# Attention scores from two float32r pieces, even and odd heads in two 64-row tiles of the TensorE array

## What was changed

q and k are kept as two float32r pieces in place of three bfloat16 ones, so that three products of pieces stand in 48 rows and the two pieces of the maximum in two more. Even heads use rows 0 to 49, odd heads rows 64 to 113. Each step's two units are now of an even and an odd head. Both do their first 512 keys, then come two transposed matmuls, then both do their last 512 keys, then the other two transposed ones. Ones are set once at the start.

```diff
-PARTS = 3
-Q_PARTS = (0, 0, 0, 1, 1, 2)
-K_PARTS = (0, 1, 2, 0, 1, 0)
+PARTS = 2
+Q_PARTS = (0, 0, 1)
+K_PARTS = (0, 1, 0)
 ROWS = len(Q_PARTS) * DH
+ROW_TILE = 64
+HPS = HG // 2
...
-        self.q_stack = sb("q_stack", [P, 4, HG, HQ], BF16)
-        self.k_stack = sb("k_stack", [P, 2, HG, S], BF16)
+        self.q_stack = sb("q_stack", [P, 4, HPS, HQ], F32R)
+        self.k_stack = sb("k_stack", [P, 2, HPS, S], F32R)
...
# projection, VectorE (ScalarE's take_middle is gone as well)
-                dve.tensor_tensor(rests[i][r, 0:blocks[i], :], in_psum(i), parts[i][r, 0, 0:blocks[i], :],
-                                  ALU.subtract).then_inc(rest[i], 1)
-                dve.wait_ge(middle[i], c + 1)
-                dve.tensor_tensor(parts[i][r, 2, 0:blocks[i], :], rests[i][r, 0:blocks[i], :],
-                                  parts[i][r, 1, 0:blocks[i], :], ALU.subtract).then_inc(low[i], 1)
+                dve.tensor_tensor(parts[i][r, 1, 0:blocks[i], :], in_psum(i),
+                                  parts[i][r, 0, 0:blocks[i], :].bitcast(F32), ALU.subtract).then_inc(low[i], 1)
...
# attention, TensorE
+            def unit_half(J, unit, index, slot, half_r, kh):
+                side, pair, t = unit // SIDE, unit // QT % HPS, unit % QT
+                if kh == 0:
+                    ge(pe, item_done, index - 1)
...
+                rows = slice(side * ROW_TILE, side * ROW_TILE + ROWS)
+                ins = pe.matmul(m.psum[:, S_BANK + 2 * slot + kh, :],
+                                m.q_stack[rows, half_r % 4, pair, t * P:(t + 1) * P],
+                                m.k_stack[rows, half_r // 2 % 2, pair, kh * 512:(kh + 1) * 512],
+                                start=True, stop=True)
+                if kh == 1:
+                    ins.then_inc(item_full, 1)
...
+                rows = slice(h % 2 * ROW_TILE, h % 2 * ROW_TILE + ROWS + PARTS)
                 pe.matmul(m.psum[:, ST_BANK + i % ST_BANKS, :],
-                          m.k_stack[0:ROWS + PARTS, r // 2 % 2, h, s * P:(s + 1) * P],
-                          m.q_stack[0:ROWS + PARTS, r % 4, h, :], start=True, stop=True).then_inc(st_full, 1)
+                          m.k_stack[rows, r // 2 % 2, h // 2, s * P:(s + 1) * P],
+                          m.q_stack[rows, r % 4, h // 2, :], start=True, stop=True).then_inc(st_full, 1)
...
-                    for pair in range(2):
+                    for kh in range(2):
+                        for side in range(2):
+                            if units:
+                                _, _, unit, index, slot = units[side]
+                                unit_half(J, unit, index, slot, half_r, kh)
                         if on:
-                            st(J, r, s, 2 * pair)
-                            st(J, r, s, 2 * pair + 1)
-                        if units:
-                            _, kind, unit, index, slot = units[pair]
-                            item(J, r, kind, unit, index, slot, half_r)
...
# attention, VectorE, the max item
                         chain.then(dve.tensor_copy(max_parts[:, par, 0, :], row))
-                        ins = dve.tensor_tensor(max_rest[:, :], row, max_parts[:, par, 0, :], ALU.subtract)
-                        ins.then_inc(item_done, 1)
-                        dve.wait_ge(item_done, index + 1)
-                        chain.then(dve.tensor_copy(max_parts[:, par, 1, :], max_rest[:, :]))
-                        dve.tensor_tensor(max_parts[:, par, 2, :], max_rest[:, :], max_parts[:, par, 1, :],
-                                          ALU.subtract).then_inc(parts_ready, 1)
+                        dve.tensor_tensor(max_parts[:, par, 1, :], row, max_parts[:, par, 0, :].bitcast(F32),
+                                          ALU.subtract).then_inc(item_done, 1)
```

More of the change, by code:

```diff
@@ L27 @@
 U32 = mybir.dt.uint32
+F32R = mybir.dt.float32r
 ALU = mybir.AluOpType
@@ L192, in _ @@
             dve.memset(m.ones[:, :], 1.0)
+            dve.memset(m.k_stack[32:64, :, :, :].bitcast(F32), 1.0)
+        @block.gpsimd
+        def _(pool):
+            pool.memset(m.k_stack[96:128, :, :, :].bitcast(F32), 1.0)
 def load_x(sp, m, io, c, semaphore):
@@ L233, in of_group @@
         b, hg = g // (GROUPS // B), g % (GROUPS // B)
-        return dram[bass.ds(b, 1), :, bass.ds(hg * GF, GF), :].rearrange("o s (h d) t -> d (o s) h t", h=HG)
+        return dram[bass.ds(b, 1), :, bass.ds(hg * GF, GF), :].rearrange("o s (i j d) t -> d (o s) j i t", i=HPS, j=2)
     def load_q(self, sp, J, r):
         slot, qh = r % 4, r % 2
[L239 to L242, removed]
+        src = self.of_group(self.q_dram, 2 * J + r // 2)[:, :, :, :, qh * HQ:(qh + 1) * HQ]
+        for side in range(2):
+            for j, part in enumerate(Q_PARTS):
+                at = side * ROW_TILE + j * DH
+                sp.dma_start(self.m.q_stack[at:at + DH, slot, :, :].bitcast(F32),
+                             src[:, part, side, :, :]).then_inc(self.q_loaded[slot], 16)
     def load_k(self, sp, J, r):
@@ L251, in load_k @@
             src = self.of_group(self.k_dram, 2 * J + r)
[L252 to L256, removed]
+        for side in range(2):
+            for j, part in enumerate(K_PARTS):
+                if self.shared:
+                    one = src[:, part, :, :].to_broadcast([DH, HPS, S])
+                else:
+                    one = src[:, part, side, :, :]
+                at = side * ROW_TILE + j * DH
+                sp.dma_start(self.m.k_stack[at:at + DH, slot, :, :].bitcast(F32), one).then_inc(self.k_loaded[slot], 16)
 def dft_views(m):
@@ L285, in projection @@
     high = [sem("q_high"), sem("k_high")]
-    rest = [sem("q_rest"), sem("k_rest")]
-    middle = [sem("q_middle"), sem("k_middle")]
     low = [sem("q_low"), sem("k_low")]
@@ L300, in projection @@
     xt = [cut(i * W, W).rearrange("p (c t) -> p c t", c=KC) for i in range(2)]
-    rests = [cut((2 + i) * W, W).rearrange("p (c t) -> p c t", c=KC) for i in range(2)]
-    parts = [cut(4 * W + i * W * PARTS // 2, W * PARTS // 2).bitcast(BF16).rearrange(
+    parts = [cut((2 + i * PARTS) * W, W * PARTS).bitcast(F32R).rearrange(
         "p (s c t) -> p s c t", s=PARTS, c=KC) for i in range(2)]
@@ L331, in body @@
                     sp.dma_start(dst.rearrange("o s r t -> r (o s) t"),
-                                 parts[i][0:KR, :, 0, :]).then_inc(stored[i], 16)
+                                 parts[i][0:KR, :, 0, :].bitcast(F32)).then_inc(stored[i], 16)
                 else:
                     sp.dma_start(dst.rearrange("o s (c r) t -> r (o s c) t", r=P),
-                                 parts[i][:, :, :, :].rearrange("p s c t -> p (s c) t")).then_inc(stored[i], 16)
+                                 parts[i][:, :, :, :].rearrange("p s c t -> p (s c) t").bitcast(F32)).then_inc(stored[i], 16)
             if isinstance(c, int) and c == CHUNKS - 3:
@@ L371, in gpsimd @@
             pool.memset(m.v_group[:, :, :, :, DH:DH + 1], 1.0).then_inc(presets, 1)
-            pool.wait_ge(presets, 2)
-            pool.memset(m.k_stack[ROWS:ROWS + PARTS, :, :, :], 1.0)
     def vector(dve, part="rest"):
@@ L424, in take_high @@
             act.copy(parts[i][r, 0, 0:blocks[i], :], in_psum(i)).then_inc(high[i], 1)
[L426 to L429, removed]
         def body(J, u):
@@ L434, in body @@
                 take_high(0, c)
-                if not shared:
-                    take_middle(0, c)
                 take_high(1, c)
@@ L443, in body @@
                 return
-            if shared:
-                take_middle(0, c)
-            take_middle(1, c)
             act.wait_ge(v_full, c + 1)
@@ L467, in body @@
                 for i, w in enumerate((wq, wk)):
-                    ge(pe, rest[i], c)
+                    ge(pe, low[i], c)
                     for blk in range(blocks[i]):
@@ L530, in attention @@
     UNITS = HG * QT
+    SIDE = UNITS // 2
+    MAX_LOADS = 16 * 2 * PARTS
+    HEAD_AT = (0, 1, 2, 3)
     with ExitStack() as ctx:
@@ L537, in attention @@
         item_full, item_done = sem("item_full"), sem("item_done")
-        parts_ready = sem("max_parts_ready")
         max_loaded = [sem(f"max_loaded{i}") for i in range(2)]
@@ L548, in attention @@
         minus_max = ctx.enter_context(nc.sbuf_tensor(f"minus_max_{layer}", [P, 2, UNITS], F32))
-        max_parts = ctx.enter_context(nc.sbuf_tensor(f"max_parts_{layer}", [UNITS, 2, PARTS, P], BF16))
-        max_rest = ctx.enter_context(nc.sbuf_tensor(f"max_rest_{layer}", [UNITS, P], F32))
+        max_parts = ctx.enter_context(nc.sbuf_tensor(f"max_parts_{layer}", [UNITS, 2, PARTS, P], F32R))
         inverse = ctx.enter_context(nc.sbuf_tensor(f"inverse_{layer}", [P, 2, UNITS], F32))
@@ L586, in items @@
                 if 0 <= half < HALVES:
-                    out += [(s, "unit", UNITS // 2 * second + 2 * (s % (KT // 2)) + i) for i in range(2)]
+                    out += [(s, "unit", SIDE * side + QT * second + s % QT) for side in range(2)]
```

(81 more changed lines are left out.)

## The computation

```python
# B, S, D, H = 4, 1024, 256, 16; DH = 16; all float32
q = (x @ Wq).reshape(n, s, H, DH); k = (x @ Wk).reshape(n, s, H, DH); v = ...   # layer 0
attn = softmax(einsum('nqhd,nkhd->nqkh', q, k) / sqrt(DH), over k)
z = einsum('nqkh,nkhd->nqhd', attn, v)
...
q = (x @ Wq.T) in 16 heads; k = x @ Wk.T; v = x @ Wv.T          # layer 1: one k and v for all heads
dist = softmax(einsum('bhqd,bkd->bhqk', q, k) / sqrt(DK)); att = einsum('bhqk,bkd->bhqd', dist, v)
```

## The kernel as it stood

| What | Value |
|---|---|
| Time, median of three runs | 2180.35 us |
| The three runs | 2181.32, 2180.35, 2172.97 us |
| Span of the profiled execution, first to last instruction | 2165.8 us (the profile gives no separate time for it) |
| TensorE matmul, busy | 2078.0 us (96%) |
| VectorE, busy | 1717.1 us (79%) |
| ScalarE, busy | 1330.2 us (61%) |
| Maxima on VectorE (L823) | 1204.4 us in 1024 instructions |
| Maxima matmuls on TensorE (L693) | 624.1 us in 2048 |
| Transposed score matmuls (L730) | 618.4 us in 2048 |
| Value matmuls (L714) | 545.5 us in 4096 |
| Mean granted TensorE clock | 0.976 of full speed |

### One profiled run, no edit

One profiled execution on the slowest core, in us unless ns is written; L12 is line 12 of the kernel. 1 busy time (PEld: TensorE's weight loads), 2 busy tenths in 40 slices (PEclk: granted clock), 3 DMA queues, 4 the chain that ended last, 5 costly groups with the idle time before them and its releaser, 6 DMA issues. The chain is left out here.

```text
span 2165.8 us, 37853 instructions
## 1 busy us (share of the span) xinstructions
PE 2078.0 (96%) x10928; PEld 864.4 (40%) x10928; DVE 1717.1 (79%) x2750; ACT 1330.2 (61%) x2548; POOL 199.9 (9%) x414
## 2 busy tenths in 40 slices
PE   7999999999999999799999879999999999999987
PEld 4533333333333332488888432323333332333244
DVE  5688888888888886387878658888888888888744
ACT  4537777777777777433332334777777777777775
POOL 1200000000000000123332100000000000000136
PEclk9999999999999999999999887999999999999988
DMA  7521112111112210000000150112111111211002
GB/s 255 160 47 36 31 30 51 30 30 37 30 30 44 37 30 2 1 1 0 0 0 1 47 124 20 31 31 49 33 30 38 30 30 32 50 30 30 1 10 68
DMA packets 86156, 84.66 MB, mean 39 GB/s; under 512 B 17449, under 2 KB 73778, under 8 KB 86066
## 3 DMA queue, kind: packets, MB, share of 16 engines
q1 hardware_dynamic: 85106, 82.82, 16.4%
q10 hardware_dynamic: 960, 0.85, 0.1%
HBM read 59.37 MB, written 23.46 MB: 38 GB/s over the span
## 5 line engine op out<-in xcount | busy, mean ns | idle before, releaser
L823 DVE TENSOR_REDUCE minus_max<-psum 128x1 f32<-128x1024 f32 x1024 | 1204.4, 1217 | 174.2 <-PE psum L693 172.0
L796 ACT ACTIVATE scratch<-psum 128x512 f32<-128x512 f32 x2048 | 1065.7, 604 | 439.7 <-PE psum L730 439.6
L693 PE MATMUL psum<-k_stack,q_stack 96*128 96x512 bf16 x2048 | 624.1, 386 | 21.7 <-PEq L498 14.0
L730 PE MATMUL psum<-q_stack,k_stack 99*128 99x512 bf16 x2048 | 618.4, 382 | 15.6 <-ACT scratch L796 14.9
L714 PE MATMUL psum<-scratch,v_group 128*32 128x512 f32 x4096 | 545.5, 605 | 0.5 <-ACT scratch L782 0.4
L730 PEld LDWEIGHTS psum<-q_stack,k_stack 99*128 99x128 bf16 x2048 | 167.6, 97 | 563.2 <-ACT scratch L796 492.6
L693 PEld LDWEIGHTS psum<-k_stack,q_stack 96*128 96x128 bf16 x2048 | 192.4, 98 | 217.2 <-DVE minus_max L823 60.7
L989 PE MATMUL psum<-expert_w_sb,scratch 128*128 128x256 f32 x1024 | 236.2, 382 | 0.1
L989 PEld LDWEIGHTS psum<-expert_w_sb,scratch 128*128 128x128 f32 x1024 | 189.8, 190 | 29.1 <-DVE scratch L1220 3.3
L714 PEld LDWEIGHTS psum<-scratch,v_group 128*32 128x32 f32 x4096 | 80.6, 107 | 213.9 <-ACT scratch L796 182.6
L670 POOL COPY v_group<-v_res 128x512 f32 (+1 forms) x32 | 19.5, 613 | 1414.1 <-PE psum L714 1362.8
(11 more groups left out here) (122 smaller groups left out, 1315.1 us busy)
## 6 DMA issues: line engine op xcount, KB each, us to landing
q_stack<-q_parts SPq DMA_DIRECT2D x384, 64.0 KB, 2.2
k_stack<-k_parts SPq DMA_DIRECT2D x192, 128.0 KB, 4.1
q_parts<-scratch SPq DMA_DIRECT2D x16, 768.0 KB, 3.8
k_parts<-scratch SPq DMA_DIRECT2D x8, 768.0 KB, 3.8
x_res<-in_x SPq DMA_DIRECT2D x8, 512.0 KB, 8.3
out<-x_res SPq DMA_DIRECT2D x8, 512.0 KB, 2.9
q_stack<-max_parts SPq DMA_DIRECT2D x192, 4.0 KB, 1.7
expert_w_sb<-in_expert_w SPq DMA_DIRECT2D x2, 1024.0 KB
```

The source lines that it names most:

```text
L693: ins = pe.matmul(banks[:, kh, :], m.q_stack[0:ROWS, half_r % 4, h, t * P:(t + 1) * P], m.k_stack[0:ROWS, half_r // 2 % 2, h, kh * 512:(kh ...
L730: pe.matmul(m.psum[:, ST_BANK + i % ST_BANKS, :], m.k_stack[0:ROWS + PARTS, r // 2 % 2, h, s * P:(s + 1) * P], m.q_stack[0:ROWS + PARTS, r ...
L796: act.activation(probs[s % P_SLOTS][:, h, :], m.psum[:, ST_BANK + i % ST_BANKS, :], ACT.Exp, scale=SCALE).then_inc(exp_done, 1)
L823: dve.tensor_reduce(minus_max[:, par, unit:unit + 1], banks, AX.XY, ALU.max, negate=True).then_inc(item_done, 1)
```

## Expected

TensorE was taken to pace the old attention, VectorE the new one while waiting longer: 140 us from steps plus 25 us from small items, less perhaps 5 us, gave 2340 us, range 2260 to 2540 us.

## Measured

New time over old: 1.150, so slower.

The changed kernel takes 2504.72 us (median of four runs, 2502.17 to 2509.07) against 2176.91 us before: a ratio of 1.150, 95% interval 1.145 to 1.155. It is 328 us slower. The profiled execution took 2502.17 us, with a span of 2500.2 us against 2165.8 us.

What follows compares the result with a forecast made beforehand.

Steps and rivals of the forecast that it cites:

- the step's wait: VectorE's wait for TensorE in each attention step: about 0.75 us against 0.48 us, 140 us in 512 steps.
- the small items: Small items of an attention half, now on VectorE's path instead of TensorE's: about 0.4 us in each of 64 halves, 25 us.
- TensorE bounds the old order: Attention before the change: a step takes 2.84 us, of which VectorE works 2.36 us and waits 0.48 us for TensorE.
- VectorE becomes the limit: Attention step after the change: TensorE needs some 2 us, less than VectorE's 2.36 us of work.
- Pairs in two row tiles do run side by side: Maxima and transposed matmuls: four float32r pairs side by side take about 0.9 us a step in place of 1.7 us.
- the bfloat16 rate that the sum had assumed: Float32r pairs in attention: each pair at the spacing of successive bf16 matmuls, about 0.21 us.
- that of the float32 matmul: Alternative rate for float32r, twice the bf16 time per column: wait grows about 0.4 us a step, time goes to 2550 us.
- VectorE waits longer: End of every attention step: both slots incomplete, so a step takes 3.11 us, 0.27 us more.
- the chain: After VectorE's last maximum: release, weight load, odd first matmul, transposed ones, then even second matmul to its end; about 0.75 us.
- The term of 0.22 us: In the wait after VectorE's last maximum: the other transposed matmul, before the even second matmul, 0.22 us.
- 5 us less in the projection and maximum chains: Projection and maximum chains, shorter after the change: return perhaps 5 us.
- The strongest way to the other side: Even unit complete before the odd maximum ends: no wait, step 2.36 us, kernel about 1960 us; chance of faster 0.12.

Runs made afterwards that it cites:

- all three kernels with the float32r pieces in row tiles: The changed kernel, 2504.72 us; it with each unit's matmuls together, 2155.34 us; it with four transposed matmuls moved behind the maxima matmuls, split kept, 2584.58 us.

## Afterwards

### Why the prediction was right in direction and too small in size

The main cause is the split order of the maxima matmuls. Each step, the odd unit's first matmul needs the slot whose maximum VectorE takes last, and the even unit's second matmul stands behind it on TensorE, so VectorE finds nothing complete and waits 0.90 us where it waited 0.48. With each unit's two matmuls put back next to each other and all pieces and tiles of the change kept, the kernel took 2155.3 us in place of 2504.7, at nearly the same mean clock (0.937 and 0.932). With the split alone put into the kernel before, it took 2541.2 us (one run) in place of 2179.2, the median of the kernel before when measured again beside it. The split costs 5.3 us in a usual half with the new tiles (27.70 against 22.37) and 5.8 us with the old ones (29.17 against 23.38).

The Trainium skill, "TensorE: Matmul & The Clock Gate", Part 3 on packing small matmuls, says that matmuls start and end in program order, even when they lie in different tiles. The trace agrees. In one step of the changed kernel the first transposed matmul lies in the even tile, where the last matmul had started at 601.18, and ScalarE had been without work since 601.17; yet it starts only at 601.84, right behind the odd unit's weight load at 601.75.

The forecast was 160 us of loss, the span grew by 334. Of the missing 174 us the step's wait makes 75, the small items 36, and the rest of the kernel 63, as follows.

Point by point:

- That TensorE bounds the old order held. That its load falls so far that VectorE becomes the limit was not reached even where each unit's two matmuls stood next to each other: VectorE still waited 0.25 to 0.40 us a step for TensorE, whose fourth transposed matmul waited for ScalarE in its turn. Pairs in two row tiles do run side by side, as forecast: in the changed kernel the even unit's second matmul starts at 605.43 and the next one in its tile at 605.66, 0.23 us per pair where one bfloat16 matmul alone stood 0.21 to 0.22 us from the next. So float32r ran at the bfloat16 rate that the sum had assumed, and not at that of the float32 matmul.
- That VectorE waits longer held, and the chain was named rightly; it was mis-sized, and this is the main step that failed. Forecast from VectorE's last maximum on: 0.1 us for release and weight load, 0.22 us to the even second matmul, 0.386 us to its end, 0.03 us to VectorE, 0.75 us in all. Measured: 0.05 us to the odd weight load, 0.09 us until the transposed matmul starts, 0.33 us until the even second one starts, 0.40 and 0.03 us: 0.90 us. The term of 0.22 us was 0.33, and the transposed matmul did not start with the odd one but 0.09 us later. The rows point to weight loads that nothing hides: the first float32r matmul of a tile after the stall is recorded at 0.49 us, the next ones at 0.39 to 0.40, and with the bfloat16 pieces, whose loads are half as long, the first distance after the stall was 0.23 us. That makes 0.42 us more a step in place of 0.27, 215 us in place of 140.
- The small items were put at 25 us and cost 61. The step with the output item went from 3.32 to 4.25 us, since the full wait follows the item as well: the next odd unit waits for it.
- That nothing else changes, but for 5 us less in the projection and maximum chains, was wrong by some 63 us net. Stretches at 1.2 GHz became more frequent (mean clock 0.976 before, 0.932 after): the untouched last stage took 114 us in place of 91, and the stretch from the second layer's last maximum to its last exponential 51 us in place of 32. The stretches before and between the attentions gave back 14 us. No term of the sum stood for the clock, and what made it fall stays open.
- The strongest way to the other side, an even unit complete before the odd maximum ends, is what the kernel with the change's pieces and tiles but whole units comes near: a wait of 0.25 to 0.40 us, not zero, and 2155 us rather than 1960.

### What to carry to other kernels

Work in program order on one engine should finish a buffer before it starts the next one that can stall: here two interleaved halves made both buffers wait for the later release, and gains in matmul time could not reach the end. Cost such a wait as a chain after the release: the stalled instruction, everything in front of the instruction that completes the other buffer, and its full latency, with the weight loads that nothing hides. And when a change gives TensorE other matmuls, put a term for its clock into the sum, for the stages that follow as well: all three kernels with the float32r pieces in row tiles ran at mean clocks of 0.871 to 0.937, the kernel before at 0.976.

### What the runs showed of the hardware

A float32r weight load of 128 columns is recorded at 183 ns (median in the changed kernel), about as long as the 190 ns of the float32 ones, while the bfloat16 ones took 96 to 98 ns (medians in the kernel before). The Trainium skill, "TensorE: Matmul & The Clock Gate", section on weight-path modes, says that fast weight load is not used for float32. The difference agrees with that. The sentence doesn't name float32r; the durations here put it with float32.

The clock did not follow TensorE's waits alone. With the split order and the old bfloat16 pieces TensorE was busy for 86% of the span and waited 0.48 us in each step, and the mean clock was 0.972 (one run); with the new pieces and each unit's two matmuls next to each other it was busy for 95%, and the mean clock was 0.937. Which property of the new matmuls counts (type, rows, or two at a time) was not tried.

Running the score matmuls in pairs does not make the kernel faster by as much, even where each unit's two matmuls stand next to each other: a usual half gained 1.0 us (22.37 against 23.38), which is 65 us in 64 halves, but the kernel only 24 us (medians 2155.3 and 2179.2). In the profiled execution the mean granted clock was 0.937 against 0.976. The stretches from the last maximum to the last exponential took 50 and 49 us in the two layers, at clocks of 0.63 and 0.58, against 34 and 32 us at 1.00, and the last stage took 97 us at 0.76 against 91 at 0.83. That is 38 us of the 60 by which the two profiled spans (2160.7 against 2165.8 us) miss the 65; the remainder was not traced.
